# Modulation rows spread over all stages, output weights and gates earlier, query blocks moved, identity products on TensorE

**Profiler page.** How to read it: one execution, slowest core, us unless ns; L and a number is a source line. 1 busy time by engine, 2 the same in 40 slices (tenths; PEclk the granted TensorE clock), 3 DMA queues, 4 the chain that set the end, 5 groups by cost and what they waited for, 6 DMA issues and landing times.

```text
span 712.5 us, 9868 instructions; the slowest of 8 cores (698.8 to 712.5 us)
## 1 busy us (share of the span) xinstructions
PE 619.0 (87%) x3884; PEld 394.2 (55%) x3884; DVE 476.7 (67%) x760; ACT 277.4 (39%) x513; POOL 299.2 (42%) x170
## 2 busy tenths in 40 slices
PE   2359999997998899899998999999994499959997
PEld 2249799895674354353543535435341256848785
DVE  5796955354885988879878797876980541557342
ACT  1336373522003445354554544535453034252310
POOL 1148564638323444434745447443472063332000
PEclk8579999998998899797998999979797599988999
DMA  8997233278813315242252422520005622740011
GB/s 247 320 282 250 89 112 121 65 217 209 164 61 138 129 61 119 88 101 79 90 119 89 100 80 64 117 89 2 30 2 23 149 81 70 229 131 1 30 43 47
DMA packets 82018, 79.07 MB, mean 111 GB/s; under 512 B 57202, under 2 KB 63730, under 8 KB 81204
## 3 DMA queue, kind: packets, MB, share of 16 engines
q1 hardware_dynamic: 81972, 78.44, 39.9%
HBM read 67.79 MB, written 10.50 MB: 110 GB/s over the span
## 4 chain that ended last, share of the span: by engine, by line
PE 59%; DVE 20%; DMA 14%; ACT 2%; POOL 2%; issue 1%; SPq 1%; DVEq 0%; ACTq 0%; POOLq 0%
PE ps L1507 11%; PE ps L1521 9%; PE ps L1481 9%; PE ps L1669 8%; PE ps L1448 7%; DVE stage_l L1070 6%; DVE maxp L1191 4%; PE ps L1464 4%; PE ps L1532 4%; DMA stage_g<-in_wT 4%; DMA stage_g<-in_wo 3%; DMA wv_raw<-in_wv 3%; PE ps L1555 2%; DVE rden L1224 2%; DMA q_scratch<-qhl 2%; PE ps L1418 2%
## 5 line engine op out<-in xcount | busy, mean ns | idle before, releaser
L1002 ACT ACTIVATE probs<-ps 128x512 f32<-128x512 f32 (+1 forms) x320 | 164.0, 533 | 204.8 <-PE ps L1507 114.3
L825 POOL TENSOR_TENSOR probs<-probs,probs 128x1920 f32<-128x1920 f32 (+3 forms) x64 | 151.7, 2375 | 179.8 <-ACT probs L1002 171.2
L1191 DVE TENSOR_REDUCE maxp<-ps 128x1 f32<-128x512 f32 (+2 forms) x320 | 180.4, 599 | 65.0 <-PE ps L1481 45.6
L1481 PE MATMUL ps<-kst,qst 96*128 96x512 f32 (+2 forms) x320 | 134.3, 437 | 21.7 <-DVE maxp L1191 16.8
L1507 PE MATMUL ps<-qst,kst 98*128 98x512 f32 (+1 forms) x320 | 145.8, 462 | 4.7 <-ACT probs L1002 3.2
L1507 PEld LDWEIGHTS ps<-qst,kst 98*128 98x128 f32 x320 | 65.5, 206 | 87.5 <-ACT probs L1002 43.0
L1521 PE MATMUL ps<-probs,v 128*32 128x512 f32 (+15 forms) x1024 | 93.3, 439 | 0.0
L1481 PEld LDWEIGHTS ps<-kst,qst 96*128 96x128 f32 x320 | 67.9, 214 | 33.5 <-DVE maxp L1191 25.2
L1070 DVE CUSTOM_DVE_ANT_0 stage_l<-stage_l,silu_late 128x1024 f32<-128x1024 f32 x32 | 77.5, 2421 | 0.4 <-DMA stage_l<-in_wmodT 0.4
L721 POOL TENSOR_TENSOR hT<-hf,hT 128x512 fp32r<-128x512 f32 x32 | 48.3, 1520 | 48.9 <-ACT hT L871 48.6
L1555 PE MATMUL ps<-wo,ot 128*128 128x512 f32 x192 | 48.6, 410 | 19.6 <-DVE wo L1242 19.6
(11 more groups left out here) (126 smaller groups left out, 658.1 us busy)
## 6 DMA issues: line engine op xcount, KB each, us to landing
stage_l<-in_wmodT SPq DMA_DIRECT2D x32, 512.0 KB, 3.3
stage<-in_wmodT SPq DMA_DIRECT2D x8, 1024.0 KB, 19.8
kst<-k_scratch SPq DMA_DIRECT2D x24, 256.0 KB, 5.3
qst<-q_scratch SPq DMA_DIRECT2D x24, 256.0 KB, 4.7
xa<-in_x SPq DMA_DIRECT2D x4, 1024.0 KB, 7.7
k_scratch<-qhl SPq DMA_DIRECT2D x8, 512.0 KB, 3.4
stage_q<-in_wq SPq DMA_DIRECT2D x4, 1024.0 KB, 8.0
q_scratch<-qhl SPq DMA_DIRECT2D x8, 512.0 KB, 2.9
```

The source lines that it names most:

```text
L825: nc.gpsimd.tensor_tensor(both, both, probs[second % PB][:, 2 * j + 1:NT, :, :], ALU.add).then_inc(pair_added, 1)
L1002: nc.scalar.activation(probs[tile % PB][:, u0:u1, :, :].rearrange("p u h r -> p (u h r)"), s_exp[:, n % 2, 0:(u1 - u0) * P], ACT.Exp, scal ...
L1191: nc.vector.tensor_reduce(maxp[:, g % 2, u, t0 // ROUND_TILES:t0 // ROUND_TILES + 1], s_max[:, r % RING_BUFS, 0:(t1 - t0) * P], AX.X, ALU. ...
L1481: ins = nc.tensor.matmul(s_max[:, r % RING_BUFS, 0:(t1 - t0) * P], qst[i][0:3 * D, u, :], kst[i][0:3 * D, t0 * P:t1 * P], start=True, stop ...
```

**Starting point.**

- time, median of 3: 711.82 us (711.28 to 714.24)
- profiled execution, its own time: 714.27 us
- span of its slowest core (5): 712.5 us
- spans of all cores: 698.8 to 712.5 us
- median core of die 0: 702.1 us, granted clock 0.923
- median core of die 1: 708.7 us, granted clock 0.904

**Computes.**

```python
mod = (_silu(c) @ wmod).reshape(2, 6, 1, -1)
sa, ca, ga, sb, cb, gb = (mod[:, i] for i in range(6))
ga = (2 * (ga >= 0) - 1) * jnp.maximum(jnp.abs(ga), 0.25)     # gb likewise
h = _layernorm(x) * (1 + ca) + sa
x = x + ga * attention(h, Wq, Wk, Wv, Wo)                     # rope, causal, softmax
h = _layernorm(x) * (1 + cb) + sb
x = x + gb * (h @ W.T + b + routed_low_rank(h, A, B, gate_w, gate_b))   # top 1 of 4 ranks
```

**Change tried.** The lead's rows come in pieces of one block and not two. Of the 32 late blocks, 12 (now the gates of both halves first) are loaded and summed early, between the rotations and norms of chunks 0 to 2; 12 stand in groups 1 to 6, two in each, at steps 18 and 28; 8 stand in group 7; group 0 has none. The gates are derived and stored in group 3 instead of group 7. The output weights are asked for at the start of group 7, ahead of its late rows. The first query block is computed before the values of chunk 3, blocks 1 to 6 between the early maximum rounds, and block 7 in steps 1 to 7 of group 0. TensorE gets 20 and then 12 products of the identity with itself in the lead. Cut to its core:

```diff
-MOD_ORDER = [i * KB + k for k in range(KB) for i in range(2)] + list(range(2 * KB, NBLK))
-LEAD = KB
-LATE = NBLK - BLK_PER_PIECE * LEAD
-LATE_BUFS = 3
-LATE_GROUPS = HKV - 1
-LATE_IN = [LATE // LATE_GROUPS + (g < LATE % LATE_GROUPS) for g in range(LATE_GROUPS)] + [0]
-LATE_FIRST, LATE_STRIDE = 8, 5
-LEAD_SLOT = (0, 1, 2, 3, 4, 5, 6, 2)
-LEAD_BEFORE = (None,) * 7 + (2,)
+MOD_ORDER = [i * KB + k for k in range(KB) for i in range(2)] + [i * KB + k for i in (2, 5, 3, 4) for k in range(KB)]
+LEAD = 2 * KB
+LEAD_HOMES = (56, 60, 64, 68, 168, 8, 160, 164, 180, 184, 190, 194, 0, 4)
+EARLY_HOMES = (160, 164, 168)
+LATE_HOMES = (188, 136, 140)
+EARLY_LATE = 12
+LATE = NBLK - LEAD
+LATE_STEPS = [()] + [(18, 28)] * 6 + [(0, 2, 4, 6, 11, 16, 21, 26)]
+LATE_BEFORE = [EARLY_LATE + sum(len(steps) for steps in LATE_STEPS[:g]) for g in range(HKV + 1)]
+assert LATE_BEFORE[HKV] == LATE
+GATES_GROUP = 3
+assert LATE_BEFORE[GATES_GROUP] >= 2 * KB
+
+
+def lead_before(j):
+
+    return j - len(LEAD_HOMES) + 4 if j >= len(LEAD_HOMES) else None
+
+
+def lead_home(j):
+
+    return j if j < len(LEAD_HOMES) else lead_before(j)
...
-    return [("k", n, m) for m in range(KVB)] + values[:1] + ([("q", CHUNKS, 0)] if n == CHUNKS - 1 else []) + values[1:]
+    return [("k", n, m) for m in range(KVB)] + ([("q", CHUNKS, 0)] if n == CHUNKS - 1 else []) + values
...
-EARLY_FROM = 3
-EARLY_TAIL = 7
-SHIFT_FIRST = 5
-EARLY_PIECES = [(m, k) for m in range(EARLY_FROM, QB) for k in range(0, KB, Q_PIECE)]
+EARLY_FROM, EARLY_TO = 1, QB - 1
+EARLY_TAIL = 4
+SHIFT_FIRST = 4
+EARLY_PIECES = [(m, k) for m in range(EARLY_FROM, EARLY_TO) for k in range(0, KB, Q_PIECE)]
+LAST_Q = [1 + 2 * i for i in range(KB // Q_PIECE)]
+LAST_Q_TURNED, LAST_Q_HIGH = 9, 12
...
+                def load_early(j):
+                    bufs = len(EARLY_HOMES)
+
+                    sp.wait_ge(mod_out, LEAD + j - bufs + 1 if j >= bufs else (8, 8, LEAD)[j])
+                    sp.dma_start(stage_e[j % bufs][:, :], rows_of(LEAD + j)).then_inc(early_in[j % bufs], 16)
 
                 def load_late(j):
-                    if j >= LATE_BUFS:
-                        sp.wait_ge(mod_out, BLK_PER_PIECE * LEAD + j - LATE_BUFS + 1)
-                    first = (BLK_PER_PIECE * LEAD + j) * P
-                    sp.dma_start(stage_l[j % LATE_BUFS][:, :], io["wmodT"][first:first + P, :]).then_inc(late_in[j % LATE_BUFS], 16)
+                    bufs = len(LATE_HOMES)
+                    i = j - EARLY_LATE
+                    if i >= bufs:
+                        sp.wait_ge(mod_out, LEAD + j - bufs + 1)
+                    sp.dma_start(stage_l[i % bufs][:, :], rows_of(LEAD + j)).then_inc(late_in[i % bufs], 16)
...
                     load_x(0, half)
                 load_lead(0)
+                load_lead(1)
                 sp.dma_start(wk_raw[:, :, :], rows(io["wk"])).then_inc(wk_in, 16)
                 sp.dma_start(wv_raw[:, :, :], rows(io["wv"])).then_inc(wv_in, 16)
-                load_lead(1)
+                load_lead(2)
+                load_lead(3)
                 for half in range(2):
                     load_x(1, half)
-                for j in range(2, 5):
+                for j in range(4, 10):
                     load_lead(j)
                 sp.wait_ge(silu_copied, 1)
                 sp.dma_start(SILU[0:1, :], silu[0:1, :]).then_inc(silu_out, 16)
-                load_lead(5)
+                load_lead(10)
+                load_lead(11)
                 load_rope(0)
-                for j in range(6, LEAD):
+                for j in range(12, LEAD):
                     load_lead(j)
+                load_early(0)
+                load_early(1)
                 for half in range(2):
                     load_x(2, half)
                 for half in range(2):
                     load_x(3, half)
+                load_early(2)
                 sp.dma_start(mask_f[:, :, :], io["mask"]).then_inc(mask_in, 16)
-                for n in range(CHUNKS):
-                    if n == 2:
-                        load_wq(0)
-                        load_wq(1)
+
+                def store_keys(n):
                     (_, i0, m0), (_, i1, m1) = rot_units(n)
                     store(n, i0, m0)
                     load_rope(n + 1)
                     store(n, i1, m1)
+
+                store_keys(0)
+                load_early(3)
+                load_early(4)
+                store_keys(1)
+                load_wq(0)
+                load_wq(1)
+                for j in range(5, 8):
+                    load_early(j)
+                store_keys(2)
+                for j in range(8, EARLY_LATE):
+                    load_early(j)
+                store_keys(3)
...
+                queries = rot_units(CHUNKS)
+                store(CHUNKS, *queries[0][1:])
+                is_stored(queries[0][1])
+                load_q(0, first_q)
                 load_wq(2)
                 load_wq(3)
-                for _, i, m in rot_units(CHUNKS):
+                for _, i, m in queries[1:EARLY_TO]:
...
+                for g in range(HKV):
+                    if g:
+                        shift_rows(g)
+                    else:
+                        store(CHUNKS, *queries[EARLY_TO][1:])
+                        for i in (NROT - 2, NROT - 1):
+                            is_stored(i)
+                        sp.wait_ge(silu_out, 16)
+                        sp.dma_start(silu_late[:, :], SILU[0:1, :].broadcast_to((P, C))).then_inc(silu_in, 16)
+                        for j in range(EARLY_LATE, EARLY_LATE + len(LATE_HOMES)):
+                            load_late(j)
+                    if g and g + NST - 1 < HKV:
+
+                        sp.wait_ge(scores_ready, g * NS)
+                        load_q(g + NST - 1, loaded[(g + NST - 1) % NST])
+                        load_k(g + NST - 1, slice(0, T), loaded[(g + NST - 1) % NST])
+                    if g == GATES_GROUP:
+                        sp.wait_ge(mod_final, 2)
+                        for gi, first in enumerate((2 * KB, 5 * KB)):
+                            sp.dma_start(GATES[gi, :].rearrange("(k p) -> p k", p=P),
+                                         mod[:, first:first + KB], allow_slow_non_contiguous=True).then_inc(gates_out, 16)
+                    if g == HKV - 1:
+                        sp.wait_ge(max_scores, LAST_USE[HKV - 1] + 1)
+                        for i in range(F_STAGE):
+                            load_piece_g(i)
+                    late = [j + len(LATE_HOMES) for j in range(LATE_BEFORE[g], LATE_BEFORE[g + 1]) if j + len(LATE_HOMES) < LATE]
+                    for j in late[:4]:
+                        load_late(j)
+                    if g == HKV - 1:
+                        load_piece_g(F_STAGE)
+                        for j in late[4:]:
+                            load_late(j)
...
-                        pool.wait_ge(mod_out, BLK_PER_PIECE * LEAD)
+                        pool.wait_ge(mod_out, LEAD + EARLY_LATE)
...
+                        if g == 0 and j == 0:
+                            low_rot(NROT - 1)
...
+                        high_rot(NROT - QB)
...
+                    if n == LAST_Q_HIGH:
+                        high_rot(NROT - 1)
...
                 modulation(0)
+                modulation(1)
                 weight_low(WK_SPLIT)
                 weight_low(WV_SPLIT)
-                modulation(1)
+                modulation(2)
+                modulation(3)
                 sums_of(1, 0)
                 variance(1)
-                modulation(2)
+                modulation(4)
+                modulation(5)
                 norm(1)
-                for j in range(3, LEAD):
+                for j in range(6, LEAD):
                     modulation(j)
+                early_block(0)
+                early_block(1)
                 for u, i, _ in rot_units(0):
                     rotate(0, u, i)
                 sums_of(2, 0)
@@ -1155,24 +1220,26 @@
                     rotate(1, u, i)
                 sums_of(3, 0)
                 variance(3)
+                for j in range(2, 6):
+                    early_block(j)
                 norm(3)
                 for u, i, _ in rot_units(2):
                     rotate(2, u, i)
+                for j in range(6, EARLY_LATE):
+                    early_block(j)
                 weight_low(WQ_SPLIT)
                 for u, i, _ in rot_units(3):
                     rotate(3, u, i)
-                weight_low(WQ_SPLIT + 1)
+                u, i, _ = rot_units(CHUNKS)[0]
+                rotate(CHUNKS, u, i)
+                for m in range(1, QB // 2):
+                    weight_low(WQ_SPLIT + m)
...
-                    if s >= LATE_FIRST and (s - LATE_FIRST) % LATE_STRIDE == 0:
-                        late = (s - LATE_FIRST) // LATE_STRIDE
-                        if late < LATE_IN[g]:
-                            late_block(sum(LATE_IN[:g]) + late)
-                    if n == LATE_GROUPS * NS:
+                    if s in LATE_STEPS[g]:
```

(112 more changed lines are left out.)

32 lines of the change are left out of this document (8 added, 24 removed).

**Predicted.** Where the change acts most, the kernel was taken to wait for data asked for too late; TensorE becomes the loop's limit. 18 - 2 + 14 - 3 + 5 + 1 = 33 us less than 711.8: 679 us, range 663 to 694.

**After the run.** Change in run time: -5.7%.

The changed kernel takes 672.71 us (median of 4, 668.35 to 682.98) beside 712.52 us for the kernel before on the same chip: ratio 0.9432, 95% interval 0.9364 to 0.95. The profiled execution took 674.56 us; the span of its slowest core, core 0, is 672.4 us.

The account below looks back on a forecast made before the run.

Parts of the forecast that it names:

- The wait for the output weights closes: Start of group 7: gates stored in group 3, weights asked for earlier, so the 23.58 us hole closes, about 18 us less.
- 2 us back for eight rows: Group 7: VectorE gets eight moved late rows but is little busy there, so 2 us are lost again.
- The loop gains 2 us in each of seven groups: Attention loop: fewer late rows on VectorE, TensorE then the limit, so 2 us of a possible 6 per group, 14 us.
- Early rows cost 3 us: Ahead of the loop: twelve rows fill VectorE's free time but stand before own parts and query weights, 3 us lost.
- the query block moved ahead gains 5 us: First query block, computed ahead of the values, shortens the wait in which the chain holds its 8.78 us store: 5 us.
- the identity products at most 1 us: Lead: identity products on TensorE leave it bound by its transfers, 1 us gained at most.
- The strongest way to the other side: Own parts wait for all twelve early rows, query stage 20 us later, loop gives nothing back: about 717 us; slower 0.04.

**Why the prediction was right in its time and wrong in two of its parts.**

The forecast was 33 us less, 679 us, range 663 to 694. Measured: 39.8 us less, 672.71 us. In the mean of the cores the gain in the loop was 30 us larger than forecast, and the stages ahead of the loop, forecast to gain 3 us, lost 14.2 us. That these two errors went opposite ways, and left the time near the forecast, is luck.

**The main cause of the outcome is that TensorE no longer stalls in each attention group, and keeps its full clock.** Groups 1 to 6 fell from 266.8 to 227.4 us in the mean of the cores, 39.4 of 43.2 us. Before, a late row (one block of wmod multiplied and summed on VectorE) at step 8 of each group started behind GpSimd's longest sum and took 4.20 us instead of 1.21; four reciprocals and another row stood around it, TensorE waited about 12 us in all for its maxima, and with these waits its clock went to half once in a group, 52.4 us in all. What the half clock cost can be estimated: 39.4 - 12.1 us of waits (mean of the cores) = 27.3 us for 51.5 us less at half clock, about half a microsecond for each. With the changed kernel's two rows put back to steps 8 and 13, nothing else, the kernel took 705.72 us, and groups 1 to 6 took 263.0 us (35.6 us more, with 12.9 us of waits and 42.6 us more at half clock: again about half a microsecond for each). And with its four rows at steps 1, 5, 18 and 28, group 5 of the kernel before took 38.1 us instead of 44.9, as with two rows in the changed kernel. So it was the place of the rows that cost the time, and up to four rows in a group their number did not. Five at good places were not seen without a new wait: with the fifth at step 37 the row of shifts, which TensorE needs to start the next group, came late and groups took up to 47.4 us. In the first of these groups, though, all but 38.2 us of its 41.6 us on core 3 was that wait. How the cost divides between the held row and the row of step 13 behind it was not measured.

Point by point:

- *The wait for the output weights closes: 18 us less, 2 us back for eight rows.* Right in mechanism, the gain a little high: group 7 fell by 11.8 us, not 16. The first piece of the weights lands in 3.7 to 5.4 us once the gates' store is not ahead of it. With that store put back ahead, the kernel took 13.4 us more, and the first piece took 13.0 to 20.9 us. The 2 us for the eight rows were right: with none in group 7 it took 47.6 us instead of 49.6. So it is the 18 that was too large, by 4 us. Part of the hole stayed: in the chain of core 5 stand a late row of 6.95 us to land, and then the first copy of weights with 4.66 us, which begins within a sum of GpSimd.
- *The loop gains 2 us in each of seven groups, because VectorE loses 2 or 3 rows and TensorE becomes the limit: 14 us.* This is the term that was mis-sized: 43.9 us (39.4 in groups 1 to 6, 4.5 in group 0). It took TensorE as the limit once 2 us are gained. TensorE is indeed busy 48.81 us of 50 from 300 us on, in the kernel before on core 5, but at a granted clock of 0.90:

```profile
300.00:350.00 50.00, 48.81 (x354) 23.51 (x350) 43.03 (x66) 25.00 (x50) 25.03 (x11) 0.90 0.33 85
```

So there was slack: the same 306 instructions of a group fit into 38.1 us at 1.00. The chain of waits showed the 4.20 us row; what the clock does with TensorE's waits stands in the clock column, not in the chain, and was not added.
- *Early rows cost 3 us, the query block moved ahead gains 5 us, the identity products at most 1 us.* Wrong in sign: lead and stages to the loop lost 14.2 us (3.0 and 11.2), some 3 us of it with the clock of 0.81 on cores 0 and 1; on the other six the loss is 11.3 us. With all late rows back in the loop and the query blocks left as changed, group 0 started at 221.0 us (before 221.8, changed kernel 235.9, 233.9 to 234.1 in two variants with the same code up to there). So the early rows were mis-sized: about 13 us instead of 3. The query block moved ahead gained 2.4 us in that run at most, not 5. Without the identity products the lead ended at 72.0 us and not at 74.0, so they gained nothing. The forecast looked at VectorE's free time (3.37 us busy of 20) and not at when a row's data could be there. The issuing queue asks for early row 5 (counted from 0) only after both keys of chunk 1 are stored and 2 MB of query weights are asked for; on core 3 it went out at 107.48 us and took 10.27 us to land, and VectorE, which runs in order, stood idle for 12.55 us with the norm of chunk 3 behind it:

```profile
117.78 1.23 DVE L1125 CUSTOM_DVE_ANT_0 stage_e<-stage_e,silu 128x1024 f32<-128x1024 f32 x1 [12.55 <-DMA stage_e<-in_wmodT]
...
118.93 2.98 DVE L1167 TENSOR_SCALAR xa<-xa,mv,rstd 128x1024 f32<-128x1024 f32 x4
```

- *The strongest way to the other side: the query stage waits for the early rows and starts 20 us later, and the loop gives nothing.* Its first half came true for about 11 of the 20 us, read at the start of group 0; its second half did not.
- The norm put ahead of early rows 2 to 5 recovered only some 1 us, since it then waited 8.07 us for GpSimd. So the wait for early row 5 alone does not explain the loss; which of the several waits around the twelve rows would give it back is open. So is what the constants' loads, issued behind the weights before the change, added to the wait of 23.58 us: with the store of the gates alone ahead, the first piece took 13.0 to 20.9 us (16.0 to 24.2 us on the eight cores of the kernel before).

**What to carry to other kernels.**

Before you count busy time on an engine in a loop as a floor, look at the granted clock of the same window: a short wait that comes back in every turn costs its own length and then the half clock that goes with it, here 39.4 us with waits of 12.1. Place an instruction that can stand anywhere by what the other engines do at that step, not only by the gaps of its own engine, and ask for each moved instruction when its data can be there and which in-order queue sends it. A small store of many tiny pieces ahead of a large load can hold it, here for 13 to 21 us instead of 4 to 5; move it to where nothing waits behind it.

**What the hardware showed that was not expected.**

- A VectorE product of two inputs in SBUF (128x1024) took 1.21 us alone and 4.17 to 4.20 us in all 48 cases where it began 1.2 us into a GpSimd sum of 4.30 us, and it ended 1.1 us after the sum: not slowed but held until the sum ended.
- TensorE's waits of 1.3 us at the longest, 12.1 us in six groups, went with 52.4 us at half clock (means of the cores). With the rows of the kernel before at steps 18, 22, 26, 30 and 37, a single wait of 1.3 us in a group was followed by up to 23.9 us at half clock.
- The 20 and 12 products of the identity raised the granted clock from 10 to 40 us of core 3 from 0.60 to 0.77, and the lead did not end earlier (74.0 us with them, 72.0 without, mean of the cores). The DMA engines were busy 1.00 and 0.98 of that stretch, at 320 and 312 GB/s.
- Two gate stores of 4 KB, which land in 10 to 14 us, held the 512 KB load issued behind them for 13.0 to 20.9 us on the eight cores; without them ahead the same load took 3.7 to 5.4 us.
